# The last batch's mix from 16-bit pieces turned by DMA, in an attention and FFN block

**Trace summary.** One profiled execution on the slowest core, in us unless ns is written; L12 is line 12 of the kernel. 1 busy time (PEld: TensorE's weight loads), 2 busy tenths in 40 slices (PEclk: granted clock), 3 DMA queues, 4 the chain that ended last, 5 costly groups with the idle time before them and its releaser, 6 DMA issues.

```text
span 303.1 us, 4818 instructions
## 1 busy us (share of the span) xinstructions
PE 294.0 (97%) x1818; PEld 206.1 (68%) x1818; DVE 251.7 (83%) x421; ACT 161.3 (53%) x246; POOL 78.9 (26%) x65
## 2 busy tenths in 40 slices
PE   7999999999999999999999999999999999999991
PEld 7788888886844444457677777777777777777641
DVE  3879789797868989897998889899797879788764
ACT  4797559977455567573364435555554432345320
POOL 1346524434100001000542504206544300510030
PEclk9999999999999999999999999999999999999998
DMA  7912980491208769100306400303244300030004
GB/s 277 424 64 95 422 352 0 103 233 47 103 10 305 170 155 243 23 0 2 69 1 117 94 2 0 141 0 72 48 91 71 138 2 0 2 138 3 0 1 144
DMA packets 34634, 31.56 MB, mean 104 GB/s; under 512 B 30256, under 2 KB 30512, under 8 KB 33200
## 3 DMA queue, kind: packets, MB, share of 16 engines
q1 hardware_dynamic: 34320, 30.69, 34.1%
q10 hardware_dynamic: 288, 0.52, 0.5%
HBM read 19.67 MB, written 4.19 MB: 79 GB/s over the span
## 4 chain that ended last, share of the span: by engine, by line
PE 76%; DVE 10%; ACT 6%; POOL 2%; issue 2%; DMA 2%; DVEq 0%; POOLq 0%
PE sc L448 29%; PE slot L491 23%; PE sc L440 14%; PE slot L422 7%; DMA xraw<-xT 2%; DVE st L845 1%; PE sc L532 1%; POOL xs L1257 1%; PE slot L377 1%; DVE mixT L866 1%; DVE nmax L832 1%; ACT work L617 1%; ACT xn L643 1%; ACT work L612 1%; ACT xs L630 1%
## 5 line engine op out<-in xcount | busy, mean ns | idle before, releaser
L491 PE MATMUL slot<-W,hid 128*128 128x512 f16 x346 | 94.8, 379 | 0.3 <-DVE xraw L1086 0.3
L448 PE MATMUL sc<-rows,W_sums 128*128 128x256 f16 x448 | 58.7, 273 | 0.0
L743 ACT ACTIVATE hid<-work 128x512 f16<-128x512 f32 x44 | 27.7, 630 | 52.9 <-DVE work L1076 33.6
L448 PEld LDWEIGHTS sc<-rows,W_sums 128*128 128x128 f16 x448 | 43.8, 98 | 17.0
L448 PE MATMUL sc<-rows,W 128*128 128x256 f16 x384 | 49.8, 273 | 0.0
L738 ACT ACTIVATE craw<-craw,usc 128x512 f32<-128x512 f32 x32 | 21.4, 714 | 50.4 <-issue 50.4
L448 PEld LDWEIGHTS sc<-rows,W 128*128 128x128 f16 x384 | 37.6, 98 | 14.6
L491 PEld LDWEIGHTS slot<-W,hid 128*128 128x128 f16 x346 | 33.6, 98 | 17.5 <-DVE xraw L1086 0.8
L422 PE MATMUL slot<-mixT,xs 128*128 128x512 f32 x192 | 45.1, 392 | 0.1
L440 PE MATMUL sc<-rows,W 128*128 128x512 f16 x192 | 43.2, 379 | 0.0
L422 PEld LDWEIGHTS slot<-mixT,xs 128*128 128x128 f32 x192 | 35.7, 188 | 7.5 <-DVE mixT L866 0.3
(11 more groups left out here) (122 smaller groups left out, 405.9 us busy)
## 6 DMA issues: line engine op xcount, KB each, us to landing
wraw<-wu SPq DMA_DIRECT2D x8, 768.0 KB, 4.5
xraw<-xT SPq DMA_DIRECT2D x4, 1024.0 KB, 5.6
X<-x SPq DMA_DIRECT2D x4, 1024.0 KB, 10.1
out<-xraw SPq DMA_DIRECT2D x3, 1024.0 KB, 3.9
up_sum<-wu SPq DMA_DIRECT2D x3, 768.0 KB, 5.3
craw<-ctxT SPq DMA_DIRECT2D x3, 512.0 KB, 5.7
out<-xraw SPq DMA_DIRECT2D x3, 256.0 KB, 2.9
craw<-ctxT ACTq DMA_DIRECT2D x2, 256.0 KB, 3.6
```

The costliest lines, as they stand in the source:

```text
L448: last = MM(sc[:, bank, j * H:(j + 1) * H], weight(n + j, which, k), rows_block((n + j) // NU, ap, slice(blk, blk + 1))[:, 0, :, k, :], st ...
L491: return MM(slot[:, t, :], hid16[:, hp, n % T, t * P:(t + 1) * P], down_weight(n), start=(n % NU == 0 and hp == HI), stop=(stop and hp == LO))
L743: A(hid16[:, HI, n % T, :], hid[:, n % 2, :], ACT.Copy).then_inc(hid_hi, 1)
```

**Old kernel.**

| | before |
|---|---|
| median of 3 runs | 304.84 us (304.2 to 304.96) |
| profiled execution | 304.81 us, span 303.1 us |
| TensorE busy | 294.0 us (97%) |
| VectorE busy | 251.7 us (83%) |
| ScalarE busy | 161.3 us (53%) |
| GpSimd busy | 78.9 us (26%) |
| mean granted TensorE clock | 0.996 |

**Reference program.**

```
q = ctx @ Wq.T + bq ; k = ctx @ Wk.T + bk            # 512 x 128 each
attention = softmax(q @ k.T)                         # 512 x 512
x = x + tanh(g0) * (layernorm(x) @ attention.T)      # "mix"
g = layernorm(x) @ gate_w.T * gate_s                 # weights are -1, 0 or 1; 1408 wide
u = layernorm(x) @ up_w.T * up_s
x = x + tanh(g1) * ((silu(g) * u) @ down_w.T * down_s)
```

**Change tried.** For the last batch, VectorE normalises x (`normal_x`) and divides the attention, whose row sums are scaled by 1 / 2^14 first. ScalarE rounds both to 16 bits, GpSimd subtracts for the low pieces, and eight transposing DMAs turn them. `last_mix` makes the 48 products from these pieces: first high by high for all four row tiles, then the two mixed products; FFN unit 0 follows it. The last batch needs no `shift`. The row statistics of the FFN's normalisation and batch 0's normalisation move to later places, and the sums of units 0 and 1's weights come first, at units 6 and 8, with those of units 2 to 4 at unit 9.

```
-SUM_UNITS = (slice(2, 5), slice(0, 2), slice(5, 8), ...
+SUM_UNITS = (slice(0, 2), slice(2, 5), slice(5, 8), ...
...
-            return SUMS * ((2, 2, 3, 3, 4, 5, 5)[pair_of(n)] if ...
+            return SUMS * ((1, 2, 3, 3, 4, 5, 5)[pair_of(n)] if ...
...
 # SyncE
                 if u == RAW - 1:
-                    sp.wait_ge(proj_done, 2 * B)
+                    sp.wait_ge(attn_hi_in, 2 * DMA)
+                    sp.wait_ge(attn_lo_in, 2 * DMA)
...
+            def turn_tiles(rows, turned_rows, hi, hi_in, lo, lo_in):
+                for piece, done, landed in ((HI, hi, hi_in), (LO, lo, lo_in)):
+                    for h in range(2):
+                        sp.wait_ge(done, h + 1)
+                        sp.dma_start(turned_rows[:, piece, 2 * h:2 * h + 2, :, :].rearrange("p t k l -> p (t k) l"),
+                                     rows[:, piece, 2 * h:2 * h + 2, :].rearrange("p t m -> p (t m)"),
+                                     transpose=True).then_inc(landed, DMA)
...
             load_xt(2)
-            load_xt(3)
+            turn_tiles(x_rows, x_turned, x_rows_hi, x_hi_in, x_rows_lo, x_lo_in)
+            turn_tiles(a_rows, a_turned, attn_hi, attn_hi_in, attn_lo, attn_lo_in)
             turn_rows(0)
...
 # TensorE
+            def last_mix():
+                for steps, ends in ([(HI, HI)], False), ([(LO, HI), (HI, LO)], True):
+                    for t in range(T):
+                        if not ends:
+                            pe.wait_ge(x1_added, (B - 2) * T + t + 1)
+                        for n, (xp, ap) in enumerate(steps):
+                            if t == 0:
+                                pe.wait_ge(attn_hi_in if ap == HI else attn_lo_in, 2 * DMA)
+                                pe.wait_ge(x_hi_in if xp == HI else x_lo_in, 2 * DMA)
+                            for k in range(T):
+                                last = MM(slot[:, t, :], x_turned[:, xp, t, k, :], a_turned[:, ap, :, k, :],
+                                          start=(not ends and k == 0), stop=(ends and n == 1 and k == T - 1))
+                        if ends:
+                            last.then_inc(mix_done, 1)
...
-            for b in range(B):
+            for b in range(LAST_BATCH):
                 turn_attention(b, 0)
-                if b < B - 1:
-                    scores(b + 1)
-                else:
-                    gate_up(0)
+                scores(b + 1)
                 turn_attention(b, 1)
...
                 mix(b, (3,))
+            last_mix()
+            gate_up(0)
...
 # ScalarE, from batch 2's turning on
+            turned_hi_half(2, 0)
+            normal_x_hi(0)
+            normal_x_hi(1)
+            turned_hi_half(2, 1)
+            for t in range(T):
+                exp(3, t)
+            attention_hi(0)
+            attention_hi(1)
+            norm(0)
+            norm_hi(0, 0)
+            norm_hi(0, 1)
+            weights_hi(1)
             weights_hi(2)
-            turned_hi_half(b, 1)
...
 # VectorE, from batch 1's mix on
+            x1(1, 0)
+            row_stats(2, (1, 2, 3))
+            mean_scale(2)
+            x1(1, 1)
+            row_stats(3, (0, 1))
+            mix_scale(2)
+            row_stats(3, (2, 3))
+            mean_scale(3)
+            x1(1, 2)
+            x1(1, 3)
+
+            normal_x()
+            turned_lo_half(2, 0)
+            for t in range(T):
+                row_max(3, t)
+            turned_lo_half(2, 1)
+            row_stats2(0, (0, 1))
+            inverse_sums(3, 0, 2)
+            divide(3, 0)
+            divide(3, 1)
+            row_stats2(0, (2, 3))
+            inverse_sums(3, 2, 2)
+            divide(3, 2)
+            divide(3, 3)
+            variance2(0)
...
+            x1(2, 0)
+            shift2(0)
+            row_stats2(1, (0,))
+            x1(2, 1)
+            row_stats2(1, (1, 2, 3))
+            x1(2, 2)
             variance2(1)
+            x1(2, 3)
+            norm_lo(0, 0)
+            norm_lo(0, 1)
...
 # GpSimd
+            x_lo(2, 0)
+            rstd(2)
+            x_lo(2, 1)
+            x_lo(2, 2)
+            rstd(3)
+            x_lo(2, 3)
+            normal_x_lo(0)
+            normal_x_lo(1)
+            rstd2(0)
+            attention_lo(0)
+            attention_lo(1)
```

More of the change, by code:

```diff
@@ L27 @@
 AHEAD = 2
+LAST_BATCH = 3
+ATT = 2.0 ** 14
 FIRST_PAIR, AFTER_PAIRS = 11, 43
@@ L43 @@
 GATE_BANK, UP_BANK = 1, 3
-SUM_UNITS = (slice(2, 5), slice(0, 2), slice(5, 8), slice(8, 10), slice(10, 11), slice(0, 2))
+SUM_UNITS = (slice(0, 2), slice(2, 5), slice(5, 8), slice(8, 10), slice(10, 11), slice(0, 2))
 HALVES = (slice(0, S // 2), slice(S // 2, S))
@@ L75, in flamingo_kernel @@
         rows01 = sb("rows01", [P, 2, 2, BLOCKS, 2, 2, P], f16)
+        hid_at = nc.sbuf_base
         hid16 = sb("hid16", [P, 2, T, S], f16)
@@ L99, in flamingo_kernel @@
         work = sb("work", [P, T, S])
+        xraw_at = nc.sbuf_base
         xraw = sb("xraw", [P, T, S])
+        x_rows = nc.alloc_sbuf_tensor_at("x_rows", [P, 2, T, S], f16, offset=xraw_at)
+        a_rows = nc.alloc_sbuf_tensor_at("a_rows", [P, 2, T, S], f16, offset=csp1_at)
+        x_turned = nc.alloc_sbuf_tensor_at("x_turned", [P, 2, T, T, P], f16, offset=rows01_at + 4 * T * S)
+        a_turned = nc.alloc_sbuf_tensor_at("a_turned", [P, 2, T, T, P], f16, offset=hid_at)
         xn = sb("xn", [P, T, S])
@@ L126, in flamingo_kernel @@
         rinv = sb("rinv", [P, T])
+        rsmall = sb("rsmall", [P, T])
         odd = sb("odd", [P, NU])
@@ L167, in flamingo_kernel @@
             "stats_raw", "stats_ready", "var_ready", "rstd_ready", "s1_ready", "scale_ready"))
+        sums_small, attn_hi, attn_lo, attn_hi_in, attn_lo_in = (sem(n) for n in (
+            "sums_small", "attn_hi", "attn_lo", "attn_hi_in", "attn_lo_in"))
+        x_normed, x_rows_hi, x_rows_lo, x_hi_in, x_lo_in, mix_scale_ready = (sem(n) for n in (
+            "x_normed", "x_rows_hi", "x_rows_lo", "x_hi_in", "x_lo_in", "mix_scale_ready"))
         mix_done, shifted, x1_added = sem("mix_done"), sem("shifted"), sem("x1_added")
@@ L236, in sums_before @@
         def sums_before(n):
-            return SUMS * ((2, 2, 3, 3, 4, 5, 5)[pair_of(n)] if pair_of(n) < 7 else len(SUM_UNITS) if n + 1 >= 3 * NU else 5)
+            return SUMS * ((1, 2, 3, 3, 4, 5, 5)[pair_of(n)] if pair_of(n) < 7 else len(SUM_UNITS) if n + 1 >= 3 * NU else 5)
         def row_sums_of(b):
@@ L617, in divide, with attention_hi, normal_x_hi @@
                 A(work[:, t, :], work[:, t, :], ACT.Copy, scale=rinv[:, t:t + 1]).then_inc(attn_ready, 1)
+            def attention_hi(h):
+                act.wait_ge(attn_ready, LAST_BATCH * T + 2 * h + 2)
+                A(a_rows[:, HI, 2 * h:2 * h + 2, :], work[:, 2 * h:2 * h + 2, :], ACT.Copy).then_inc(attn_hi, 1)
+            def normal_x_hi(h):
+                act.wait_ge(x_normed, 2 * h + 2)
+                act.wait_ge(xt_lo, LAST_BATCH * T)
+                A(x_rows[:, HI, 2 * h:2 * h + 2, :], xn[:, 2 * h:2 * h + 2, :], ACT.Copy).then_inc(x_rows_hi, 1)
             def turned_hi_half(b, h):
@@ L637, in norm @@
                 act.wait_ge(shift2_ready, b + 1)
+                if b == 0:
+                    act.wait_ge(x_rows_lo, 2)
                 if b > 0:
@@ L686, in _ @@
             x_hi(0, 1)
-            for b in range(B - 1):
+            for b in range(2):
                 turned_hi_half(b, 0)
@@ L692, in _ @@
                     context_hi(3)
[L693 to L696, removed]
                 turned_hi_half(b, 1)
@@ L709, in _ @@
                 if b > 0:
-                    weights_hi(b - 1)
+                    weights_hi(0)
                 x_hi(b + 1, 2)
[L712 to L717, removed]
+                x_hi(b + 1, 3)
+            turned_hi_half(2, 0)
[10 more added lines that the diff above has]
+            weights_hi(1)
             weights_hi(2)
-            turned_hi_half(b, 1)
             def silu(n):
@@ L775, in _ @@
                         shift(2, n - 2 * NU - 6)
-                    if n in (3 * NU + 6, 3 * NU + 8):
-                        shift(3, n - 3 * NU - 6)
-                        shift(3, n - 3 * NU - 5)
                     silu_pair(n, p)
@@ L835, in inverse_sums @@
                 dve.wait_ge(exp_done, b * T + t + n)
-                V.reciprocal(rinv[:, t:t + n], rsum[:, t:t + n]).then_inc(inv_ready, n)
+                sums = rsum
+                if b == LAST_BATCH:
+                    sums = rsmall
+                    V.tensor_scalar(rsmall[:, t:t + n], rsum[:, t:t + n], 1.0 / ATT, None, ALU.mult).then_inc(sums_small, n)
+                    dve.wait_ge(sums_small, t + n)
+                V.reciprocal(rinv[:, t:t + n], sums[:, t:t + n]).then_inc(inv_ready, n)
             def divide(b, t):
@@ L851, in mean_scale @@
                 dve.wait_ge(stats_ready, (b + 1) * T)
-                V.tensor_scalar(ve[:, :], mv[:, :, 1], EPS, None, ALU.add).then_inc(var_ready, 1)
+                if b < LAST_BATCH:
```

(103 more changed lines are left out.)

**Predicted.** TensorE was taken to bound the changed stage: -2.3 + 0.4 + 1.6 + 1.1 = +0.8 us, less 0.6 us for earlier sums, leaves +0.2 us: no change, 305.0 us. Range 302.2 to 306.8 us.

**After the run.** Slower: a run takes 0.87% more time than it did.

| | before | after |
|---|---|---|
| median of 6 runs | 304.76 us (304.2 to 305.1) | 307.6 us (306.16 to 308.05) |
| ratio to before | | 1.0087, 95% interval 1.006 to 1.0114 |
| profiled execution | 304.81 us, span 303.1 us | 308.04 us, span 306.3 us |

The account below looks back on a forecast made before the run.

Parts of the forecast that it names:

- What TensorE saves: Work removed from TensorE: two turnings, 2.06 us, and 48 products in 10.9 us in place of 11.14; together 2.3 us.
- Batch 2's mix begins 0.4 us late: VectorE, normalising x before its work for batch 2's mix, is about 0.4 us late, and so is that mix.
- The high pieces are waited for by 1.6 us: After batch 2's mix (ends 67.3 us), TensorE waits some 1.6 us for rounded, turned high pieces, there at 69.3 us.
- the attention's last scaling: On VectorE, the last of four scalings after statistics and inverses was to end near 65 us.
- The low pieces are waited for by 1.1 us: GpSimd's low halves land at 74.9 us; TensorE, after 20 products without them, gets there at 73.8: another 1.1 us.
- Unit 0 uncovered: Table load before unit 0's SiLU and batch 1's normalisation behind it, now uncovered, would give 306.5 us; slower 0.32.
- The load: The table load before unit 0's SiLU, put at 1.28 us.
- The earlier sums give back 0.6 us: The earlier sums take away the 0.6 us that the first pair waits for them.

**Why the prediction was wrong.**

It forecast no change, 305.0 us in a range to 306.8; measured were 307.6 us. The main cause: the change puts the normalising and scaling of the last batch on VectorE in a stretch that VectorE then fills without a pause (6.44 of 6.51 us, then 12.29 of 12.63 us busy), so TensorE, full before, waits for it there; and it takes away the work that stood between two chains on TensorE, so that unit 0's SiLU and hidden columns are waited for too. From the start of batch 2's turning (TensorE's first transposes of batch 2's attention) to FFN unit 2 it took 41.05 us in place of 37.02. With the normalisation alone left out, as a test, the kernel took 305.11 us in place of 307.74; with that, with GpSimd's low halves held back behind VectorE's small shift, and with SiLU's table and the next normalisation early, it took 303.08 us beside 304.41 before the change.

- **What TensorE saves (said: 2.3 us).** Nearly right: some 1.95 us. Two sets of eight transposes went. The prediction added their durations, 2 x 1.03 = 2.06 us, but neighbours on TensorE overlap; from start to start the two sets had taken 0.87 + 0.80 = 1.67 us. Of the 48 products, 40 took 8.92 us from the first's start to the start of what follows, so all 48 would be some 10.7 us (an estimate) in place of 10.98.
- **Batch 2's mix begins 0.4 us late (the step that failed most).** It began 1.8 us later from the turning (6.51 in place of 4.71 us), because the subtraction that it needs stood behind four scalings of x on VectorE. VectorE came to these only 54.79 - 52.23 = 2.56 us after the turning's start; before the change it had been free 54.86 - 1.73 - 51.43 = 1.70 us after it (it then waited 1.73 us for the subtraction's input), but more row statistics now stand in front. And the scalings took 2.77 us: the first 1.40 us and the others 0.53, while GpSimd was subtracting for batch 2's x from 54.62 to 55.91 us. With the scalings moved behind the subtraction, clear of GpSimd's, they took 1.91 us. The Trainium skill's page "SBUF — State Buffer", section "Who interferes with whom", says that VectorE's `tensor_scalar` can run in a mode that takes the port pair it shares with GpSimd, and that whichever comes second is blocked until the other is done. The trace agrees that it is held up: 1.40 us beside GpSimd, 0.53 us alone; which mode ran, no row shows.
- **The high pieces are waited for by 1.6 us.** Right in size: 1.45 us. It is so because two errors cancelled: counted from the turning, the attention's last scaling ended 1.3 us later than forecast (67.1 - 52.2 = 14.9 us where 65 - 51.4 = 13.6 was said), and batch 2's mix, which covers the chain behind it, was late by about as much. Both hang on VectorE. So the first gap, of 1.86 us, is not a price by itself: with the normalisation put behind the first subtraction that gap went, and only about 0.8 us came off. The second gap stays where VectorE is relieved (1.37 us with the normalisation left out); it is what rounding and DMA cost with nothing but batch 2's mix to cover them.
- **The low pieces are waited for by 1.1 us.** The length was met by luck: there is a gap of 1.30 us here, but for another reason. After eight products TensorE waited for VectorE's x1 of batch 2, to have its banks free. VectorE had stood 2.08 us in a shift of 128x4 numbers, beside GpSimd's subtraction of 2.1 us that had begun 0.07 us before it. With GpSimd made to wait for the shift, the shift took 0.16 us, the gap went, and the low pieces cost 0.66 us. The prediction counted what each engine has to do, but not that GpSimd's subtractions hold VectorE up, though the trace of before shows a like case: scaling 128x11 numbers took VectorE 0.92 us (from 70.56 us) while GpSimd subtracted until 71.45 us, and 0.16 us after the change, with GpSimd idle. The same section of the Trainium skill's page says that a VectorE instruction with two inputs in SBUF contends with a GpSimd instruction that reads SBUF; here both inputs of the shift lie there, and the trace agrees (2.08 us beside it, 0.15 to 0.16 us without).
- **Unit 0 uncovered (named as the other way the time could go, 306.5 us, and put at nothing in the sum).** It happened, and cost some 1.15 us. Unit 1's products began 4.10 us after unit 0's, where a unit's products took 3.46 us from start to start before the change, and unit 0's down came late too; with the table load and batch 1's normalisation moved ahead of unit 0's SiLU both gaps went, and unit 2 came 1.1 to 1.2 us sooner from the turning. The load was sized right, 1.28 us. The Trainium skill's page "ScalarE: Activation LUTs", section "What ACT_TABLE_LOAD costs", gives 1.283 us for the load, as here, and 1.38 us more for a drain at each switch; no drain shows in this trace, where SiLU began 1.29 us after the load did.
- **The earlier sums give back 0.6 us.** Right: where the first pair had waited for them, TensorE now takes 1.31 us in place of 2.04.

The sum from the turning on: the forecast had -2.3 + 0.4 + 1.6 + 1.1 = +0.8 us in the stage; from start to start it measured -1.95 + 1.8 + 1.6 + 1.4 + 1.15 = +4.0 us (41.05 - 37.02; the gap of 1.30 us is 1.4 us so counted). Of the 3.2 us between them, 1.4 are batch 2's late mix, 1.15 unit 0, and the rest the x1 and the saving. Behind the stage there are -0.7 us at the first pair and 2.40 - 4.03 + 0.73 = -0.9 us in smaller pieces that the forecast did not have (one is a wait of 0.29 us that is gone; the others were not followed), 2.4 us in all. Without these pieces the forecast would have been further off.

The medians differ by 2.8 us. The rest lies in front of the change: the turning begins between 51.34 and 53.46 us in the traces taken, with the first loads landing at different times. The ten runs of the changed kernel spread from 306.16 to 309.21 us, while those of the kernel before stayed between 303.09 and 305.18. The start of the kernel before was traced only once (51.43 us), so whether the change makes it later or less steady, and why, stays open.

**What to carry to other kernels.**

Before work is taken off the busiest engine, look at the engine that gets it, in that stretch and not over the span: VectorE, 83% busy on average, had 1.8 us free where 2.77 were put in front of what TensorE needs next. Work that stood between two steps of the busiest engine covers the chain between them; when it moves, look for what it covered, such as a table load that comes only once its input is ready. Where GpSimd holds VectorE up, as here, a large operation of GpSimd's begun just before a small one of VectorE's on the critical path can cost nearly its whole length (2.08 us for a shift of 0.16), and an added wait on the engine that has time can be a gain. Durations of neighbours that overlap do not add up to what TensorE saves: go by the distance from start to start.

**What was not expected of the hardware.**

- A VectorE operation on 128x4 numbers took 2.08 us when a GpSimd subtraction of 128x1024 had begun just before it, and 0.16 us when GpSimd was made to wait. A scaling of 128x4 numbers just ahead of batch 2's turning took 0.82 us beside a GpSimd subtraction, and 0.23 us the other two times. Statistics and x1 on VectorE, the latter with one of its two tensors in PSUM, ran at their usual 0.6 to 0.7 us a tile beside GpSimd's second half.
- ScalarE loaded SiLU's table only when the activation's own wait was over, after 6.89 us of idle time in which it could have.
